# One batch element per core: K' of the first 1024 tokens made ahead of the steps, from seven half-block products

**Profiler page.** One profiled execution on the slowest core, in us unless ns is written; L12 is line 12 of the kernel. 1 busy time (PEld: TensorE's weight loads), 2 busy tenths in 40 slices (PEclk: granted clock), 3 DMA queues, 4 the chain that ended last, 5 costly groups with the idle time before them and its releaser, 6 DMA issues.

```text
span 319.9 us, 5947 instructions; the slowest of 8 cores (318.1 to 319.9 us)
## 1 busy us (share of the span) xinstructions
PE 297.7 (93%) x2073; PEld 151.1 (47%) x2073; DVE 156.6 (49%) x377; ACT 152.8 (48%) x330; POOL 21.1 (7%) x36
## 2 busy tenths in 40 slices
PE   2879999999999999999999999999999999999940
PEld 0224444444466465445554455455455555555510
DVE  1243334441011003454756866775674686668772
ACT  3357100000521331445766676765854866666860
POOL 0004980000000000000000000000000000000002
PEclk9999999999999999999999999999999999999975
DMA  6999999999800891000000331231131241111113
GB/s 159 308 333 285 146 152 177 153 156 162 134 4 2 196 317 49 0 2 1 0 2 22 113 108 71 86 131 69 67 134 66 68 131 69 67 68 66 69 66 132
DMA packets 16255, 34.68 MB, mean 108 GB/s; under 512 B 2465, under 2 KB 4513, under 8 KB 16226
## 3 DMA queue, kind: packets, MB, share of 16 engines
q1 hardware_dynamic: 9872, 25.18, 24.0%
q0 software_dynamic: 6208, 8.86, 19.2%
q10 hardware_dynamic: 146, 0.27, 0.2%
HBM read 34.76 MB, written 8.39 MB: 135 GB/s over the span
## 4 chain that ended last, share of the span: by engine, by line
PE 89%; DMA 3%; SPq 3%; DVE 1%; issue 1%; POOLq 1%; ACT 0%; DVEq 0%; ACTq 0%
PE ps L555 18%; PE ps L599 17%; PE ps L236 15%; PE ps L571 13%; PE ps L281 9%; PE ps L361 4%; DMA P_sb<-xt 3%; PE ps L639 2%; PE ps L629 2%; SPq L482 2%; PE ps L374 1%; PE ps L612 1%; PE ps L587 1%; PE ps L583 1%; SPq L484 1%
## 5 line engine op out<-in xcount | busy, mean ns | idle before, releaser
L236 PE MATMUL ps<-wv_sb,xT_sb 128*128 128x512 bf16 x256 | 59.2, 393 | 4.3 <-DVE xT_sb L395 3.0
L555 PE MATMUL ps<-xT_sb,Kp_sb 128*128 128x512 bf16 (+3 forms) x320 | 62.1, 347 | 0.0
L599 PE MATMUL ps<-V_sb,P_sb 128*128 128x512 bf16 x256 | 61.3, 379 | 0.0
L236 PEld LDWEIGHTS ps<-wv_sb,xT_sb 128*128 128x128 bf16 x256 | 25.2, 100 | 38.8 <-issue 11.5
L571 PE MATMUL ps<-xT_sb,B_sb 128*128 128x512 bf16 x192 | 43.4, 379 | 0.0
L555 PEld LDWEIGHTS ps<-xT_sb,Kp_sb 128*128 128x128 bf16 x320 | 29.2, 98 | 27.4 <-issue 0.7
L1002 ACT ACTIVATE HT_sb<-ps,b1x_sb,w1c_sb 128x128 bf16<-128x128 f32 x79 | 29.4, 460 | 25.1 <-PE ps L623 25.1
L473 ACT ACTIVATE B_sb<-ps 128x1024 bf16<-128x1024 f32 x8 | 7.9, 1027 | 59.7 <-PE ps L281 59.7
L599 PEld LDWEIGHTS ps<-V_sb,P_sb 128*128 128x128 bf16 x256 | 23.9, 98 | 25.0
L402 DVE TENSOR_TENSOR V_sb<-ps,bvb_sb 128x512 bf16<-128x512 f32 x32 | 19.9, 683 | 31.3 <-PE ps L236 31.3
L947 ACT ACTIVATE P_sb<-ps,eb_sb 128x1024 bf16<-128x1024 f32 (+7 forms) x24 | 20.7, 863 | 22.9 <-DVE eb_sb L738 22.8
(11 more groups left out here) (118 smaller groups left out, 262.8 us busy)
## 6 DMA issues: line engine op xcount, KB each, us to landing
xs_sb<-x SPq DMA_DIRECT2D x16, 512.0 KB, 4.8
z<-xs_sb SPq DMA_DIRECT2D x15, 512.0 KB, 2.7
Kp_sb<-wv SPq DMA_DIRECT2D x16, 256.0 KB, 9.4
P_sb<-xt SPq DMA_DIRECT2D x16, 256.0 KB, 10.0
xT_sb<-xt POOLq DMA_DIRECT2D x8, 256.0 KB, 13.3
wkT_sb<-wkT POOLq DMA_DIRECT2D x8, 256.0 KB, 23.9
wqT_sb<-wqT POOLq DMA_DIRECT2D x8, 256.0 KB, 24.9
P_sb<-wvT POOLq DMA_DIRECT2D x1, 2048.0 KB, 44.9
```

The lines of the kernel that those rows point to most:

```text
L236: return t.matmul(ps[:, k * 1024 + vt * 512:k * 1024 + vt * 512 + 512], xT[:, kc * T + tt * 128:kc * T + tt * 128 + 128], wv[:, kc * D + v ...
L555: ins = t.matmul(ps[:, BASE[k] + s0:BASE[k] + s0 + sw], Kp[:, kc * T + jc * 128:kc * T + jc * 128 + 128], xT[:, kc * T + i0 + s0:kc * T + ...
L599: ins = t.matmul(ps[:, k * 1024 + vt * 512:k * 1024 + vt * 512 + 512], P[:, o:o + 128], V[:, jc * VS + vt * 512:jc * VS + vt * 512 + 512], ...
```

**Timings so far.**

| | before |
|---|---|
| median of 3 timed runs | 322.22 us (320.94 to 381.82) |
| span of the profiled execution, slowest core | 319.9 us |
| spans of the 8 cores in it | 318.1 to 319.9 us |
| granted TensorE clock, mean of a core | 0.979 to 0.984 |
| TensorE busy (matmuls) | 297.7 us, 93% of the span, 2073 matmuls |
| VectorE busy | 156.6 us, 49% |
| ScalarE busy | 152.8 us, 48% |
| PE on the chain that ended last | 89% |
| one timed run above the other two | 381.82 us |

**Computes.**

```python
B, T, D = 8, 2048, 1024                       # x: (8, 2048, 1024) float32
queries, keys, values = x @ Wq + bq, x @ Wk + bk, x @ Wv + bv
logits = einsum('bik,bjk->bij', queries, keys)
logits = where(causal, -inf, logits)          # causal: triu(k=1)
probs = softmax(logits, axis=1) / sqrt(1024)
x = layernorm(x + (x + einsum('bij,bjv->biv', probs, values)))
s = einsum('btd,dm->btm', x, Win) + bin_      # m = 64
h = relu(s[..., None] * W1 + b1)              # 16 inner units for each m
g = einsum('btmh,mh->btm', h, W2) + b2
x = layernorm(x + (x + einsum('btm,md->btd', g, Wout) + bout))
```

**Modification.** K' of tokens 0 to 1023 is made in one block of products ahead of the first step. B and x are each taken as two by two blocks: B by the two halves of its rows (the contraction) and of its columns, x by the two halves of its rows and the tokens 0 to 511 and 512 to 1023. Seven products of half blocks with shared sums (Winograd's form) give the four blocks of the result. VectorE makes four sums of x into `Tx` (the room of `wv`) and sixteen sums of B rows into free room of `Kp`. For each of two row groups `g` and two column blocks `a`, `b`, TensorE makes products of 4 matmuls; ScalarE copies the first to `ksnap` in float32 before the second is added to it in the bank, and VectorE makes the other sums and writes K'. Steps 0 to 3 have no K' unit, steps 4 to 11 keep theirs. The order of banks in the making of B, the place of the small products with `WU`, and the load of x blocks 4 to 7, which share room with `wv`, move with it.

```diff
@@ -34,13 +34,14 @@
 
 def big_slots():
 
-    slot, n = {}, 0
+    slot, n = {}, 1
     for s in range(LATE):
         for c in range(NCH[s]):
             slot["s", s, c] = n % 3
             n += 1
-        slot["k", 4 + s] = n % 3
-        n += 1
+        if s >= 4:
+            slot["k", 4 + s] = n % 3
+            n += 1
         if s >= 1:
             slot["r", s - 1] = n % 3
             n += 1
@@ -153,6 +154,8 @@
     winf = P[:, 0:2 * NDC * M].bitcast(F32)
     x1f = P[:, 8192:16384].bitcast(F32)
     bq, bk, bv = bqkv[:, 0:8], bqkv[:, 8:16], bqkv[:, 16:24]
+    Tx = wv[:, :]
+    ksnap = [P[:, 2048 + n * 1024:3072 + n * 1024].bitcast(F32) for n in range(6)]
     bvrf = B[M:M + 1, 2048:4096].bitcast(F32)
     bvrh = B[M:M + 1, 4096:5120]
 
...
@@ -198,10 +203,29 @@
     csum = ps[:, BANK7:BANK7 + 64]
     bvwp = ps[:, BANK6 + 64:BANK6 + 128]
     wp, up, qkp = BANK6 + 128, BANK6 + 136, BANK6 + 144
-    VWP = (1024, 1024 + 512, BANK6 + 256)
-    BP = (0, 1, 2, 3, 0, 1, 2, 0)
-    KP = (0, 1, 2, 0)
+    VWP = (0, 512, BANK6 + 256)
+    BP = (0, 1, 2, 3, 1, 0, 2, 1)
     VWT = ((0, 7), (7, 7), (14, 2))
+
+
+
+    KPROD = ("P1a", "P1b", "P6a", "P6b", "P2a", "P2b", "P5a", "P7a", "P5b", "P7b",
+             "P4a", "P3a", "P4b", "P3b")
+    KEVAC = ("E3a", "E3b", "E4a", "E6a", "E4b", "E6b", "E5a", "E7a", "E5b", "E7b")
+    KBANK = {"Xa": 0, "Xb": 1, "Ya": 4, "Yb": 5, "Za": 2, "Zb": 3}
+
+    def n_kprod(g, name):
+        return 14 * g + KPROD.index(name) + 1
+
+    def n_kevac(g, name):
+        return 10 * g + KEVAC.index(name) + 1
+
+    def kbank(name):
+        k = KBANK[name]
+        return ps[:, k * 512:(k + 1) * 512]
+
+    def sb_at(n, k):
+        return n * 4096 + k // 2 * 2048 + 1024 + k % 2 * 512
 
     with nc.Block() as block:
         xT3 = xT[:, :].rearrange("p (c t) -> p c t", c=NDC)
@@ -311,7 +335,7 @@
                         ins = bmm(dc, h, kc)
                 ins.then_inc(pB, 1)
             for dc in range(4, NDC):
-                t.wait_ge(aB, (1, 2, 3, 5)[dc - 4])
+                t.wait_ge(aB, (2, 1, 3, 5)[dc - 4])
                 for h in range(2):
                     for kc in range(NDC):
                         ins = bmm(dc, h, kc)
@@ -349,22 +373,65 @@
                                    winc[:, kc * M:(kc + 1) * M], start=(kc == 0), stop=(kc == 7))
             ins.then_inc(pU, 1)
 
-            for u in range(4):
-                k = KP[u]
-                if u == 0:
+            def kproduct(g, name):
+                kind, u = name[:2], "ab".index(name[2])
+                oA = 2 * g + u
+                oB = oA + 4
+                if kind == "P1":
+                    if g == 0:
+                        t.wait_ge(aB, 6)
+                    else:
+                        t.wait_ge(aXe, u + 1)
+                if kind == "P6":
+                    if g == 0:
+                        t.wait_ge(aB, 7)
+                    else:
+                        t.wait_ge(vKe, n_kevac(0, "E5" + name[2]))
+                    t.wait_ge(vSb, 16)
+                    t.wait_ge(vTx, 3)
+                if kind == "P2":
                     t.wait_ge(aB, 8)
-                if u == 3:
-                    t.wait_ge(aK, 2)
-                for h in range(2):
-                    oc = 2 * u + h
-                    for kc in range(NDC):
-                        ins = t.matmul(ps[:, k * 1024 + h * 512:k * 1024 + h * 512 + 512],
-                                       B[:, kc * D + oc * 128:kc * D + oc * 128 + 128],
-                                       xT[:, kc * T:kc * T + 512],
-                                       start=(kc == 0), stop=(kc == 7))
-                ins.then_inc(pK, 1)
+                    t.wait_ge(aSn, 2 * g + u + 1)
+                if kind == "P5":
+                    if g == 0:
+                        t.wait_ge(aB, 8)
+                    else:
+                        t.wait_ge(vKe, n_kevac(0, "E7" + name[2]))
+                if kind == "P7":
+                    t.wait_ge(vTx, 4)
+                    t.wait_ge(vKe, n_kevac(g, "E3" + name[2]))
+                if kind == "P4":
+                    t.wait_ge(vKe, n_kevac(g, "E4" + name[2]))
+                if kind == "P3":
+                    t.wait_ge(vKe, n_kevac(g, "E6" + name[2]))
+                out = kbank({"P1": "X", "P2": "X", "P6": "Y", "P7": "Y", "P4": "Y",
+                             "P5": "Z", "P3": "Z"}[kind] + name[2])
+                for k in range(4):
+                    hi = k + 4
+                    s_of = {"P5": 0, "P6": 1, "P7": 2, "P3": 3}
+                    if kind in s_of:
+                        o = sb_at(s_of[kind], k) + oA * 128
+                        lhs = Kp[:, o:o + 128]
+                    else:
+                        o = {"P1": k * D + oA * 128, "P2": hi * D + oA * 128,
+                             "P4": hi * D + oB * 128}[kind]
+                        lhs = B[:, o:o + 128]
+                    t_of = {"P5": 0, "P6": 1, "P7": 2, "P4": 3}
+                    if kind in t_of:
+                        o = t_of[kind] * 2048 + k * 512
+                        rhs = Tx[:, o:o + 512]
+                    else:
+                        o = {"P1": k * T, "P2": hi * T, "P3": hi * T + 512}[kind]
+                        rhs = xT[:, o:o + 512]
+                    ins = t.matmul(out, lhs, rhs, start=(kind in ("P1", "P6", "P5") and k == 0),
+                                   stop=(k == 3), skip_group_check=True)
+                ins.then_inc(pP, 1)
+
+            for g in range(2):
+                for name in KPROD:
+                    kproduct(g, name)
             t.wait_ge(vU, 2)
-            t.wait_ge(aK, 4)
+            t.wait_ge(aXe, 4)
             t.wait_ge(vWu, 4)
             for n in range(3):
                 t0, nt = VWT[n]
@@ -377,9 +444,9 @@
                                        start=(kc == 0), stop=(kc == 7))
                 ins.then_inc(pVw, 1)
 
-        emptied[0] = (aK, 8)
-        emptied[1] = (vVw, 4)
-        emptied[2] = (aK, 6)
+        emptied[0] = (vVw, 4)
+        emptied[1] = (vKe, 20)
+        emptied[2] = (vKe, 20)
 
         @block.vector
         def _(v):
@@ -416,6 +483,19 @@
                           bk.unsqueeze(2).to_broadcast([128, NDC, 128])).then_inc(vRep, 1)
             v.tensor_copy(bvrep.rearrange("p (c m) -> p c m", c=NDC),
                           bv.unsqueeze(2).to_broadcast([128, NDC, 128])).then_inc(vRep, 1)
+            def txq(n):
+                return Tx[:, n * 2048:(n + 1) * 2048].rearrange("p (c o) -> p c o", c=4)
+
+            def xh(h, b):
+                return xT3[:, 4 * h:4 * h + 4, b * 512:b * 512 + 512]
+
+            v.wait_ge(pV, 32)
+            v.tensor_tensor(txq(0), xh(0, 1), xh(0, 0), ALU.subtract).then_inc(vTx, 1)
+            v.tensor_tensor(txq(2), xh(1, 1), xh(0, 1), ALU.subtract).then_inc(vTx, 1)
+            v.wait_ge(vTx, 1)
+            v.tensor_tensor(txq(1), xh(1, 1), txq(0), ALU.subtract).then_inc(vTx, 1)
+            v.wait_ge(vTx, 3)
+            v.tensor_tensor(txq(3), xh(1, 0), txq(1), ALU.subtract).then_inc(vTx, 1)
             v.wait_ge(pCs, 1)
             v.tensor_tensor(winc[:, :].rearrange("p (c m) -> p c m", c=NDC),
                             winf.rearrange("p (c m) -> p c m", c=NDC),
@@ -423,6 +503,22 @@
                             ALU.add).then_inc(vWc, 1)
             v.wait_ge(vWc, 1)
             v.tensor_scalar(winc2[:, :], winc[:, :], 2.0, None, ALU.mult).then_inc(vWc, 1)
+
+            def sbk(n, k):
+                return Kp[:, sb_at(n, k):sb_at(n, k) + 512]
+
+            def bq4(k, h):
+                return B[:, k * D + h * 512:k * D + h * 512 + 512]
+
+            for k in range(4):
+                v.wait_ge(aB, k + 5)
+                v.tensor_tensor(sbk(0, k), bq4(k, 1), bq4(k + 4, 1), ALU.add).then_inc(vSb, 1)
+                v.tensor_tensor(sbk(2, k), bq4(k, 0), bq4(k, 1), ALU.subtract).then_inc(vSb, 1)
+                v.wait_ge(vSb, 4 * k + 1)
+                v.tensor_tensor(sbk(1, k), sbk(0, k), bq4(k, 0), ALU.subtract).then_inc(vSb, 1)
+                v.wait_ge(vSb, 4 * k + 3)
+                v.tensor_tensor(sbk(3, k), bq4(k + 4, 0), sbk(1, k),
+                                ALU.subtract).then_inc(vSb, 1)
             v.wait_ge(pW, 1)
             v.tensor_copy(w_s[:, :], ps[:, wp:wp + 8]).then_inc(vWu, 1)
             v.tensor_copy(WU3[:, :, 64:65], ps[:, up:up + 8].unsqueeze(2)).then_inc(vWu, 1)
@@ -433,6 +529,32 @@
                           ps[:, BANK7:BANK7 + 512].rearrange("p (c m) -> p c m", c=NDC)
                           ).then_inc(vU, 2)
             v.wait_ge(vWu, 4)
+
+            def kev(g, name):
+                kind, u = name[:2], "ab".index(name[2])
+                oA = 2 * g + u
+                oB = oA + 4
+                y, z = kbank("Y" + name[2]), kbank("Z" + name[2])
+                s1, s16, s167 = ksnap[3 * u:3 * u + 3]
+                v.wait_ge(pP, n_kprod(g, {"E3": "P6", "E4": "P7", "E5": "P4", "E6": "P5",
```

(53 more changed lines are left out.)

**Outcome.** Run time went up by 0.61%.

The change made the kernel slower by a little: 323.83 us (median of nine runs) against 321.70 us before, ratio 1.0061 with a 95% interval of 1.0034 to 1.0089, so about 2.0 us. One of the nine runs on each side (348.39 us, and 381.82 us before) was in a slower state of the chip and is left out of the ratio. The prediction was 320.9 us, range 318.4 to 323.6. Its saving was there to the hundredth; what came back in the steps was almost twice what it allowed for, and TensorE's clock took part of it.

The account below looks back on a forecast made before the run. TensorE was taken to bound the kernel. 322.2 less 3.45 saved plus 2.4 lost in the steps gave 321.2 us, stated as 320.9 since the lower of two close earlier times was 320.9; range 318.4 to 323.6.

Parts of the forecast that it names:

- What bounds the kernel: From 103 us on through the score steps: TensorE, as the chain of waits runs on its matmuls without a gap.
- The saving: K' of the first 1024 tokens: 112 matmuls, 24.2 us, in place of eight units, 27.6 us; 3.45 us off the path.
- No gap inside the block: Product block ahead of the steps: added sums lie beside the path, no gap beyond 0.2 us.
- What comes back: Steps 0 to 3, without the units that covered the softmax: 2 to 3 us lost together, nothing won back afterwards.
- the last term: Step 3 and the start of step 4, where the feed-forward work joins in: 1.2 to 1.5 us lost.
- The clock: TensorE's clock: the prediction has no term for it.
- "slower" case: VectorE's order delays each step more; steps 1 to 4 lose 6 us, giving 325 us; slower by over 2%: 0.04.

**Why the prediction was wrong.**

**What bounds the kernel.** The prediction said that TensorE bounds it where the change acts. That held for the kernel before, whose chain of waits runs on matmuls without a gap, and not for the changed one. Once steps 0 to 3 have no K' unit, their length is set by the softmax chain: maximum, exponential, scaling, then residual sum and row statistics, each behind the other on VectorE and ScalarE.

**The saving.** 112 matmuls in place of 128, 3.45 us, was right: with the eight plain units ahead of the steps the block up to step 0 took 33.66 us, with the seven products 30.20. No gap inside the block from the added sums was right too.

**What comes back.** The mechanism was named: the units had covered the softmax, and the first chunk of step 2 wants its bank before the exponential has freed it (TensorE waited 0.78 us there). The size was off, and that is the step that failed. It said 0.6 us in step 1's period, 0.6 us in step 2's, and 1.2 to 1.5 us in step 3 and the start of step 4. Taken from one step's mask matmul, of which each step has one, to the next, they measured 0.9, 0.6 and 2.8 us (2.3 in step 3's period and 0.5 in step 4's), 4.4 in place of 2 to 3. Most of the miss is the last term. The wait in step 3 alone was 1.56 us, as the feed-forward part, the residual sum and two maxima stand in one queue on VectorE.

**The clock.** Not in the prediction at all: it put this term at nothing, without a reason. In the four microseconds around that wait TensorE was busy for 2.07 us; then six of eight cores were granted 1.2 GHz in place of 2.4 for most of the next four (0.57 of full speed on average), and eight score matmuls took 3.1 to 3.3 us in place of 1.7. It costs 1.1 us on those cores. With the wait filled by twelve matmuls whose output nobody reads, no core fell, and from the first K' matmul to the last mask all eight took 188.3 to 188.6 us, the time of the two cores that had kept their clock (188.5), in place of the 189.5 to 189.7 of the other six. The Trainium skill, in "TensorE: Matmul & The Clock Gate", section "A second HAM failure mode: psum-queue depth-cycling", tells of a kernel whose TensorE idles briefly between groups of matmuls as it goes round the PSUM banks, often enough for the clock to swing between its two levels. The trace agrees in part: there were brief waits of 0.8, 0.3, 0.4 and 1.6 us, and the clock fell behind the last and came back. But it fell once, and that last wait ended with a result of VectorE, the biased feed-forward input, and not with a bank.

**The sum.** Minus 3.45, plus 4.4, plus 0.3 in step 13, minus 0.4 in the stretch behind it: 0.9 us slower where the clock held. Plus 1.1 where it fell: 2.0. Measured: 0.61% of 321.7, which is 2.0 us. That the two agree so closely is partly luck, as the metric is the slowest of eight cores: in the two profiled executions the median core went from 319.1 to 320.8 us, 1.7 more, and the slowest from 319.9 to 323.0, 3.1 more, the last because that core was already 2 us late before the first K' matmul. The prediction's "slower" case, in which VectorE's order holds each step up more than the one before until steps 1 to 4 have lost 6 us, comes near in size to the six cores with the fall (5.5 to 5.6 us) and not in its mechanism: 1.1 us of these are the clock, and the losses did not grow step by step (0.9, 0.6, 2.3, 0.5).

**The main cause**, then: the four K' units taken out of steps 0 to 3. With the old units moved ahead and no products at all, the kernel took 326.18 us, 1.0147 of before. With the products kept and a unit back in each of steps 0 to 7, the kernel took 326.60 us: the periods of steps 0 to 7 were again those of before to 0.01 us, and the loss had gone to steps 8 to 11, now empty, at 8.0 us and more. With the same products and the remaining K' work spread in halves where a step has room, it took 318.96 us, 0.9917 of before. The Trainium skill, in "Perfetto Trace Analysis", section "Optimization Strategy", advises to interleave regimes whose most-contended engines differ. The runs agree as far as they go: K' work needs TensorE, the softmax chain VectorE and ScalarE, and with the same products the kernel took 318.96 us where K' work stood beside the chain in steps 1 to 11, and 323.83 us where the change had taken them apart.

Not settled: why two of eight cores with the same waits kept their clock, and what makes step 13's period longer by 0.3 us (0.5 with the halves) and the stretch behind the last mask matmul shorter by 0.2 to 0.4 us in the kernels with the products. Of step 13 the trace shows that a small scaling on VectorE starts 0.4 us later, though VectorE is free, and that TensorE's next transposition comes behind it.

**What to carry to other kernels.**

Work of the bounding engine that stands inside a step may be the cover of another engine's chain. Before it is taken out, measure for each step how long that chain is alone: below that length a removed matmul is worth nothing. Here the first step could be emptied of its 3.45 us for free, steps 8 to 10 of about half of it, steps 4 to 6 of less than 1 us. So take work out in pieces, where each step's period still stands above its own floor. And keep the bounding engine from idling in bunches, as the clock may follow.

**What the runs showed of the hardware.**

A single wait of 1.56 us, with two of 0.3 and 0.4 us in the ten microseconds ahead, came ahead of a fall of TensorE's clock to 1.2 GHz on six of eight cores, at the same place in the program; with another order of the same work (waits of 0.5 and 1.2 us) it fell on five, with plain units ahead (0.5 and 1.2 us) on two. A wait of 1.82 us with none ahead of it in the steps, in the kernel with a unit in each of steps 0 to 7, was followed by the fall on three of eight; waits of 1.1 to 1.6 us later in that kernel, in steps 9 to 11, by none. So equal waits at equal places did not decide it. With twelve matmuls into a free bank in the 1.56 us wait it fell on none, and they cost no time. The low level lasted for about eight matmuls of 512 columns, at 0.41 us each on average in place of 0.22.
